# Loading one operand once instead of three times, and earlier in the step, in a two-layer interaction network on Trainium2

## The chip, the cores and the metric

The kernel runs on one core of a Trainium2 chip. The metric is device time in microseconds (us) for one launch. Its engines are PE (matmul; PEld is its weight load), DVE (VectorE), ACT (ScalarE), POOL (GpSimd) and SP (SyncE, which here only issues DMAs). Each engine works through its own instructions in order and waits for the others by semaphores.

## The reference, cut to what matters

For each of 1024 samples, 32 rows of 64 numbers are gathered from 32 tables. Two interaction layers then work on each of the 64 columns by itself, and a small dense tower follows.

```
e = stack(tbl_f[ids[:, f]])                      # 1024 x 32 x 64
out0 = relu(W0 . (e_h * e_m for all h, m) + b0)   # 128 rows, from 32 x 32 products
direct1 = relu(W1 . (out0[:64] * e for all pairs) + b1)   # from 64 x 32 products
z = sum over the 64 columns of [out0[64:], direct1]
y = dense tower of (z, dense_ctx)
```

The first layer is symmetric: the product of rows h and m is the same as that of m and h. So a product of row f with row f + s (mod 32) is needed for shifts s of 0 to 16 only. Shift 16, the *far* one, has 16 distinct products (h with h + 16), and is handled by itself.

## The kernel before, in words

The work is cut into T = 128 steps of 512 columns (4 of the 64 columns for 128 samples). Each step has both layers; layer 0 of step t + 1 is computed during step t. Every engine has a `step(t, par)` function, a loop over pairs of steps (of four steps on SP), and the first and last few steps written out.

What one step needs arrives by a detour through DRAM. ACT picks the step's columns from the gathered rows (`stage_block`), PE turns them, ACT copies them to `turned_x` (`copy_x`), and SP stores them twice into a DRAM scratch `features_by_row` (`store_x`, L230). From there SP loads them back with row shifts: `load_features(slot, part)` in five parts (part 0 is the plain x, two DMAs, L237; parts 1 to 4 are four DMAs each, L244), and on even steps `load_far` (L252) for the far product. All these DMAs are issued by SP on one queue, in the order that SP's `step` writes out. SP's step t loads what step t + 2 needs; before each of the parts 1 to 4 it waits with `wait_product(t, i)` until DVE has made product i of step t, because the buffer is then free.

`load_far(slot)` loads, for the two steps of a pair at once, rows h and rows h + 16 into `far_x` (96 partitions: the same 32 rows three times; two halves). Each of its six DMAs reads through an access pattern whose outermost dimension has the size 2 (the two steps' slots in the scratch), then 16 rows of 512 elements:

```
src = bass.AP(scratch, (2 * slot * F + half * Q // 2) * N,
              [[2 * F * N, 2], [N, Q // 2], [1, N]])
```

POOL multiplies the halves once per pair (`far_product`, L318), ACT rounds the result to fp32r into `far_stack` (`round_far`, L419), POOL overwrites its first 32 rows by what the rounding lost (`far_low`, L322), and PE adds it with one matmul per step (`layer0_far`, L670).

The order on each engine, as far as it is needed here:

- DVE, step t: products 0 and 1 of layer 1 (L537, L540), first product pair of layer 0 for step t + 1 (L522, needs part 1 of step t + 1), product 2, second product pair of layer 0 (L522, needs part 2 of step t + 1), the low part of product 1 (L547), product 3, the accumulation of step t - 1 (L562), products 4, 5, 6, low part of product 4, product 7 (L533), the accumulation of layer 0 (L554).
- POOL, step t: in odd steps first `far_product(t + 1)`; then the low parts of products 0, 2, 3, 5, 6 (L306), with `far_low(t + 1)` after the first of them in odd steps; some gathers for a later group (L310) in between.
- ACT, step t: four small ReLUs (L432) and the roundings of products 0 and 1 to fp32r (L411), in odd steps `round_far(t + 1)` (L419), the staging of step t + 5 (L386), the roundings 2 to 4, `copy_x`, rounding 5, the ReLU of layer 0 (L425), rounding 6, `copy_base` (L404).
- PE, step t: high parts of product 0 (L679, L681), layer 0 of step t + 1 (L664), the low part of product 0 (L688), and so on; it uses POOL's results in order.
- SP, step t: wait for the stores of step t + 3, part 0, wait for product 4, part 1, **in even steps `load_far`**, wait for product 5, part 2, `store_x(t + 4)`, wait for product 6, part 3, wait for product 7, part 4.

Of the kernel before, what the change touches and what calls it, by code (L numbers as in the profile page):

```python
# [6 lines left out]
def cin_tower_program(nc, ids, ident, w0_fwd, w0_rev, w0_far, w1, w1_plain, b1, dense, wt1a, wt1b, bt1, wt2, bt2,  # L7
# [4 lines left out]
    ACT = mybir.ActivationFunctionType  # L12
# [3 lines left out]
    Q = 32  # L16
    F = len(tables)
# [4 lines left out]
    N = ND * P  # L22
# [10 lines left out]
    GATHERED = 16 * F  # L33

    STACK = 3 * Q + 2
    FAR_LOADED = 16 * 6


    POOLED, BYDVE, PLAIN = "low by GpSimd", "low by VectorE", "plain"
# [12 lines left out]
    with ExitStack() as ctx:  # L52
        def sb(name, shape, dt=fp32):
            return ctx.enter_context(nc.sbuf_tensor(name, shape, dt))
# [4 lines left out]
        def sem(name):  # L59
            return ctx.enter_context(nc.semaphore(name))  # L60
# [18 lines left out]
        turned_x = sb("turned_x", [P, 2, P])  # L79
        feat = sb("feat", [P, 2, RT, N])  # L80
        prod0 = sb("prod0", [P, Z0 // 2, 2, N])
        far_x = sb("far_x", [3 * Q, 2, N])
        far = sb("far", [3 * Q, N])
        far_stack = sb("far_stack", [STACK, N], fp32r)
        prod1 = sb("prod1", [P, 2, N])
        full = sb("full", [P, NPOOL, 2, N])
# [34 lines left out]
        scratch = nc.dram_tensor("features_by_row", (4 * 2 * F * N,), fp32)  # L121
# [27 lines left out]
        far_loaded = sem("far_loaded")  # L149
        far_made = sem("far_made")  # L150
        far_rounded = sem("far_rounded")
# [24 lines left out]
        def wait(eng, semaphore, value):  # L176
            if not isinstance(value, int) or value > 0:
                eng.wait_ge(semaphore, value)

        def wait_full(eng, t, i):  # L180

            if i in BY_POOL:
                wait(eng, full_ready, NPOOL * t + BY_POOL.index(i) + 1)
            else:
                wait(eng, full_ps_ready, NDVE * t + BY_DVE.index(i) + 1)
# [7 lines left out]
        def wait_product(eng, t, i):  # L193

            if PAIRS[i][2] == PLAIN:
                wait(eng, prod1_ready, t + 1)
            else:
                wait_full(eng, t, i)
# [7 lines left out]
        def known(t):  # L206
            return isinstance(t, int)
# [3 lines left out]
        @block.sync  # L211
        def _(sp):
            sp.dma_start(ids_sb[:, :], ids).then_inc(ids_loaded, 16)
            sp.dma_start(ident_sb[:, :], ident).then_inc(ident_loaded, 16)
            sp.dma_start(w0_sb[:, :, :], w0_fwd).then_inc(w0_loaded, 16)
            sp.dma_start(w0r_sb, w0_rev).then_inc(w0_loaded, 16)
            sp.dma_start(w0_far_sb[:, :, :, :], w0_far).then_inc(w0_loaded, 16)
            sp.dma_start(b1_sb[:, :], b1).then_inc(b1_loaded, 16)
            sp.dma_start(w1_sb, w1).then_inc(w1_loaded, 16)
            sp.dma_start(w1_plain_sb[:, :, :], w1_plain).then_inc(w1_plain_loaded, 16)  # L220
            sp.dma_start(bt1_sb[:, :], bt1).then_inc(top_loaded, 16)
            sp.dma_start(bt2_sb[:, :], bt2).then_inc(top_loaded, 16)
            sp.dma_start(wt3_sb[:, :], wt3).then_inc(top_loaded, 16)


            def store_x(t, slot):
                wait(sp, x_copied, t + 1)
                for copy in range(2):
                    dst = bass.AP(scratch, (2 * slot + copy) * F * N, [[P, P], [1, P]])
                    sp.dma_start(dst, turned_x[:, slot % 2, :]).then_inc(x_stored, 16)  # L230

            def load_features(slot, part):
                lo, hi = LOADS[part]
                par = slot % 2
                if part == 0:
                    for q in (0, 2):
                        sp.dma_start(feat[Q * q:Q * q + 2 * Q, par, 0, :],  # L237
                                     bass.AP(scratch, 2 * slot * F * N, [[N, 2 * Q], [1, N]]))\
                            .then_inc(feat_loaded[part][par], 16)
                    return  # L240
                for q in range(4):
                    rows = slice(Q * q, Q * q + Q)
                    src = bass.AP(scratch, (2 * slot * F + 4 * (lo - 1) + q) * N, [[N, Q], [4 * N, hi - lo], [1, N]])
                    sp.dma_start(feat[rows, par, lo:hi, :], src).then_inc(feat_loaded[part][par], 16)  # L244

            def load_far(slot):

                for r in range(3):
                    for half in range(2):
                        src = bass.AP(scratch, (2 * slot * F + half * Q // 2) * N,  # L250
                                      [[2 * F * N, 2], [N, Q // 2], [1, N]])
                        sp.dma_start(far_x[Q * r:Q * r + Q, half, :], src).then_inc(far_loaded, 16)  # L252

            for t in range(2):
                store_x(t, t)
                sp.wait_ge(x_stored, 32 * (t + 1))
                for part in range(len(LOADS)):
                    load_features(t, part)
            load_far(0)
            store_x(2, 2)  # L260
            sp.wait_ge(x_stored, 96)
            store_x(3, 3)
            sp.wait_ge(base_ready, 1)

            def step(t, s):

                wait(sp, x_stored, 32 * min(t + 4, T) if known(t) else 32 * (t + 4))
                load_features((s + 2) % 4, 0)  # L270
                wait_product(sp, t, 4)
                load_features((s + 2) % 4, 1)
                if s % 2 == 0:
                    load_far((s + 2) % 4)
                wait_product(sp, t, 5)
                load_features((s + 2) % 4, 2)
                if not (known(t) and t >= T - 4):
                    store_x(t + 4, s)
                wait_product(sp, t, 6)
                load_features((s + 2) % 4, 3)  # L280
                wait_product(sp, t, 7)
                load_features((s + 2) % 4, 4)

            for t in range(4):
                step(t, t)
            with sp.Fori(1, T // 4 - 1) as four:
                for s in range(4):
                    step(four * 4 + s, s)
            step(T - 4, 0)
            step(T - 3, 1)  # L290
            sp.wait_ge(staged, T)
            sp.dma_start(top_a[0:HID, :], dense).then_inc(top_loaded, 16)
            sp.dma_start(wt1a_sb, wt1a).then_inc(top_loaded, 16)
            sp.dma_start(wt1b_sb, wt1b).then_inc(top_loaded, 16)
            sp.dma_start(wt2_sb, wt2).then_inc(top_loaded, 16)
            sp.wait_ge(top_act, 2 * J1 + 2 * J2 + 2)
            sp.dma_start(y.rearrange("b a -> a b"), y_sb).then_inc(stored, 16)
            sp.wait_ge(stored, 16)

        @block.gpsimd  # L300
        def _(pool):
# [12 lines left out]
            def far_product(t):  # L314

                wait(pool, far_loaded, FAR_LOADED // 2 * (t + 2))
                wait(pool, far_split, t)
# [63 lines left out]
        def _(act):  # L381
# [6 lines left out]
            def copy_x(t, par):  # L388
                wait(act, x_turned, t + 1)
                wait(act, x_stored, 32 * (t - 1))  # L390
                if not (known(t) and t < 4):
# [3 lines left out]
                    if par == 0:  # L395
                        wait(act, far_loaded, FAR_LOADED // 2 * (t - 2))
                nc.scalar.activation(turned_x[:, par, :], turn_x, ACT.Copy).then_inc(x_copied, 1)
# [15 lines left out]
            def round_far(t):  # L413

                wait(act, far_made, t + 2)
                wait(act, out0_ready, t)
                if known(t) and t == 0:
                    act.wait_ge(ones_set, 1)
                nc.scalar.activation(far_stack[0:3 * Q, :], far[:, :], ACT.Copy).then_inc(far_rounded, 2)  # L419

            def relu0(t):
                wait(act, out0_ready, t + 1)
# [31 lines left out]
            stage_block(4, 0)  # L454
            copy_base(0, 0)
            round_far(0)
            relu0(0)
            copy_base(1, 1)

            def step(t, par):  # L460
                relu0_swapped(t, 0)
                relu0_swapped(t, 1)
                round_pair(t, 0)
                relu0_swapped(t, 2)
                relu0_swapped(t, 3)
                round_pair(t, 1)
                if par == 1 and not (known(t) and t == T - 1):
                    round_far(t + 1)
                if not (known(t) and t >= T - 5):
                    stage_block(t + 5, 1 - par)  # L470
                round_pair(t, 2)
                round_pair(t, 3)
                round_pair(t, 4)
                if not (known(t) and t >= T - 4):
                    copy_x(t + 4, par)
                round_pair(t, 5)
                if not (known(t) and t == T - 1):
                    relu0(t + 1)
                round_pair(t, 6)
                if not (known(t) and t >= T - 2):  # L480
                    copy_base(t + 2, par)
# [363 lines left out]
```

## Time and profile before

| | |
|---|---|
| median of 3 runs | 2600.66 us (2599.2 to 2600.87) |
| the profiled execution | 2597.36 us, of which the span is 2595.5 us |
| busy share of the span | PE 83%, DVE 76%, POOL 74%, ACT 58% |
| granted TensorE clock, mean | 0.915 of full speed |
| DMA | 356.2 MB, mean 137 GB/s |

The span is the time from the first to the last instruction of one execution; the execution's own time is 1.9 us longer. Busy shares are averages over the whole span. A line number with an engine (DVE L522) names a group of instructions by its line of the program; SPq is SP's queue of DMA issues. A wait is put down to whatever came last; "issue" as its end means that the profile shows no event for it.

### The profile page before, as it was taken

Reading aid. Unit: us, or ns where it says so; the run is one execution under the profiler, and the core shown is the slowest. Engines: PE = TensorE matmul, PEld = TensorE weight load, DVE = VectorE, ACT = ScalarE, POOL = GpSimd, SP = SyncE. Lnnn points to the kernel's source line nnn. Section 1 sums busy time; section 2 is a strip of 40 time slices with the busy share of each in tenths; the row PEclk is TensorE's granted clock in tenths of the full one; section 3 lists DMA queues with packets and bytes.
Section 4 is the critical chain, followed back from the end, with each engine's and each line's share of the span. In section 5 each row is a group of like instructions: output and inputs, shape, how many; then the busy total and the mean of one; then the engine's idle time right before and its main releaser. Section 6 shows DMA issues by size and latency. Waiting matters only on the chain.

```text
span 2595.5 us, 33918 instructions
## 1 busy us (share of the span) xinstructions
PE 2144.6 (83%) x7256; PEld 1427.7 (55%) x7256; DVE 1962.3 (76%) x1818; ACT 1516.7 (58%) x2146; POOL 1931.6 (74%) x1036
## 2 busy tenths in 40 slices
PE   0588888889889889889879889889889889888889
PEld 0355555556556556556556556556556556555555
DVE  2478778778778778778778778778778778877877
ACT  0366556556556556556556556556556556656655
POOL 6478778778778778778778778778778777766763
PEclk9799899898898899899899889899889899889889
DMA  3455555555655655655555555555656556555551
GB/s 90 115 149 140 141 144 140 150 136 139 151 134 142 151 135 143 151 132 144 150 131 145 149 131 146 148 130 149 145 131 157 137 138 152 133 138 146 137 135 36
DMA packets 244528, 356.20 MB, mean 137 GB/s; under 512 B 46575, under 2 KB 79727, under 8 KB 244370
## 3 DMA queue, kind: packets, MB, share of 16 engines
q1 hardware_dynamic: 236306, 347.52, 52.8%
q0 software_dynamic: 8192, 8.40, 1.8%
q14 instruction: 26, 0.21, 0.0%
q8 instruction: 4, 0.07, 0.0%
HBM read 338.96 MB, written 16.78 MB: 137 GB/s over the span
## 4 chain that ended last, share of the span: by engine, by line
issue 25%; DVE 21%; DMA 19%; SPq 15%; PE 11%; POOL 7%; DVEq 2%; ACT 1%; ACTq 0%; POOLq 0%
DMA feat<-features_by_row 15%; SPq L252 8%; SPq L244 7%; POOL low L306 5%; DVE full_ps L540 5%; DVE low L547 4%; DVE full L537 4%; DVE acc L562 3%; DMA far_x<-features_by_row 3%; PE out L688 3%; DVE prod L522 3%; PE out L679 2%; PE out L664 2%; PE out L681 2%; POOL emb L310 1%
## 5 line engine op out<-in xcount | busy, mean ns | idle before, releaser
L306 POOL TENSOR_TENSOR low<-full,high 128x1024 fp32r<-128x1024 f32 x640 | 1522.6, 2391 | 68.6 <-ACT high L411 60.0
L688 PE MATMUL out<-low,w_high 128*128 128x512 f32 x1792 | 626.9, 432 | 362.1 <-POOL low L306 362.1
L411 ACT ACTIVATE high<-full 128x1024 fp32r<-128x1024 f32 x640 | 674.8, 1054 | 327.0 <-DVE full L537 321.2
L679 PE MATMUL out<-high,w_high 128*128 128x512 f32 x1792 | 789.6, 441 | 4.1 <-ACT high L411 4.1
L537 DVE TENSOR_TENSOR full<-hid,feat 128x1024 f32<-128x1024 f32 x640 | 766.9, 1214 | 4.4 <-ACT hid L425 0.5
L522 DVE TENSOR_TENSOR prod<-base,feat 128x1024 f32<-128x1024 f32 x256 | 311.2, 1216 | 584.3 <-DMA feat<-features_by_row 533.5
L681 PE MATMUL out<-high,w_low 128*128 128x512 f32 x1792 | 738.8, 412 | 0.0
L688 PEld LDWEIGHTS out<-low,w_high 128*128 128x128 f32 x1792 | 345.6, 197 | 540.3 <-POOL low L306 416.4
L664 PE MATMUL out<-prod,w_sb 128*128 128x512 f32 x1024 | 534.9, 649 | 16.2 <-DVE prod L522 16.2
L318 POOL TENSOR_TENSOR far<-far_x 96x512 f32<-96x512 f32 x64 | 80.5, 1258 | 511.0 <-issue 454.4
L679 PEld LDWEIGHTS out<-high,w_high 128*128 128x128 f32 x1792 | 355.3, 198 | 117.6 <-issue 22.3
L681 PEld LDWEIGHTS out<-high,w_low 128*128 128x128 f32 x1792 | 355.1, 198 | 112.8 <-issue 30.6
L419 ACT ACTIVATE far_stack<-far 96x512 fp32r<-96x512 f32 x64 | 40.3, 630 | 517.7 <-issue 517.7
L664 PEld LDWEIGHTS out<-prod,w_sb 128*128 128x128 f32 x1024 | 210.2, 217 | 195.7 <-issue 178.2
L411 ACT ACTIVATE high<-full_ps 128x1024 fp32r<-128x1024 f32 x256 | 259.7, 1014 | 93.8 <-DVE full_ps L540 89.3
L540 DVE TENSOR_TENSOR full_ps<-hid,feat 128x1024 f32<-128x1024 f32 x256 | 312.6, 1221 | 0.0
L547 DVE TENSOR_TENSOR low<-full_ps,high 128x1024 fp32r<-128x1024 f32 x256 | 310.1, 1211 | 1.0 <-ACT high L411 1.0
L432 ACT ACTIVATE hid<-out 32x512 f32<-32x512 f32 x512 | 288.0, 562 | 9.5 <-DVE prod L533 0.2
L310 POOL DMA_INDIRECT emb<-in_tbl_dram,ids_now x224 | 217.4, 971 | 35.8 <-issue 20.3
L695 PE MATMUL out<-prod,w_plain_sb 128*128 128x512 f32 x512 | 240.5, 592 | 0.0
L425 ACT ACTIVATE hid<-out 64x512 f32<-64x512 f32 x256 | 145.5, 568 | 31.9 <-PE out L670 28.4
L533 DVE TENSOR_TENSOR prod<-hid,feat 128x1024 f32<-128x1024 f32 x128 | 154.9, 1210 | 0.0
(79 smaller groups left out, 853.6 us busy)
## 6 DMA issues: line engine op xcount, KB each, us to landing
feat<-features_by_row SPq DMA_DIRECT2D x2304, 128.0 KB, 3.3
far_x<-features_by_row SPq DMA_DIRECT2D x384, 64.0 KB
features_by_row<-turned_x SPq DMA_DIRECT2D x256, 64.0 KB, 3.0
emb<-in_tbl_dram,ids_now POOLq DMA_INDIRECT x224, 3.9
full<-in_w_dram SPq DMA_DIRECT2D x1, 1024.0 KB, 8.2
emb<-in_tbl_dram,ids_sb POOLq DMA_INDIRECT x32, 2.4
emb<-in_wt_dram SPq DMA_DIRECT2D x1, 512.0 KB, 5.6
w_sb<-in_w_fwd_dram SPq DMA_DIRECT2D x1, 256.0 KB
```

The lines of the kernel that those rows point to most:

```text
L306: nc.gpsimd.tensor_tensor(low[:, j, :, :], full[:, BY_POOL.index(i), :, :], high[:, j, :, :].bitcast(fp32), op=ALU.subtract).then_inc(low_ ...
L310: nc.gpsimd.indirect_dma_start(emb[:, f, par, :], None, tables[f], bass.IndirectOffsetOnAxis(ap=ids_of_f, axis=0))\
L411: nc.scalar.activation(high[:, j, :, :], src, ACT.Copy).then_inc(high_ready, 1)
L432: last = nc.scalar.activation(hid[1][Q * q:Q * q + Q, :], out0[Q * h:Q * h + Q, :], ACT.Relu)
L522: nc.vector.tensor_tensor(prod0[:, pair, :, :], twice(base[:, :]), feat[:, par, 1 + 2 * pair:3 + 2 * pair, :], op=ALU.mult)\
L537: nc.vector.tensor_tensor(full[:, n, :, :], hidden, partners, op=ALU.mult).then_inc(full_ready, 1)
L540: nc.vector.tensor_tensor(full_ps[:, :, :], hidden, partners, op=ALU.mult)\
L547: nc.vector.tensor_tensor(low[:, j, :, :], full_ps[:, :, :], high[:, j, :, :].bitcast(fp32), op=ALU.subtract).then_inc(low_by_dve, 1)
L664: last = nc.tensor.matmul(out0[:, :], w0_sb[:, 2 * pair + half, :], prod0[:, pair, half, :], start=(pair == 0 and half == 0), stop=False)
L679: nc.tensor.matmul(out1[par][:, :], w1_high[:, j, half, :], high[:, j, half, :], start=(i == 0 and half == 0), stop=False)
L681: nc.tensor.matmul(out1[par][:, :], w1_low[:, j, half, :], high[:, j, half, :], start=False, stop=False)
L688: mm = nc.tensor.matmul(out1[par][:, :], w1_high[:, j, half, :], low[:, j, half, :], start=False, stop=last and half == 1)
```

## The change

SP's `load_far` issues two DMAs (one for each half) instead of six: `far_x` and `far` have 32 partitions instead of 96. Its call moves, in even steps, from behind part 1 (behind the wait for product 4) to behind part 0, ahead of that wait. In step 0 a wait for the first far product is put ahead of it. ACT's `round_far` writes the 32 rows of `far` to the three places of `far_stack` by three activations of 32 x 512 in place of one of 96 x 512. The counts that wait for the far load follow from `FAR_LOADED`.

```diff
-    FAR_LOADED = 16 * 6
+    FAR_LOADED = 16 * 2
...
-        far_x = sb("far_x", [3 * Q, 2, N])
-        far = sb("far", [3 * Q, N])
+        far_x = sb("far_x", [Q, 2, N])
+        far = sb("far", [Q, N])
...
             def load_far(slot):

-                for r in range(3):
-                    for half in range(2):
-                        src = bass.AP(scratch, (2 * slot * F + half * Q // 2) * N,
-                                      [[2 * F * N, 2], [N, Q // 2], [1, N]])
-                        sp.dma_start(far_x[Q * r:Q * r + Q, half, :], src).then_inc(far_loaded, 16)
+                for half in range(2):
+                    src = bass.AP(scratch, (2 * slot * F + half * Q // 2) * N,
+                                  [[2 * F * N, 2], [N, Q // 2], [1, N]])
+                    sp.dma_start(far_x[:, half, :], src).then_inc(far_loaded, 16)
...
                 load_features((s + 2) % 4, 0)
+                if s % 2 == 0:
+                    if known(t) and t == 0:
+                        sp.wait_ge(far_made, 2)
+                    load_far((s + 2) % 4)
                 wait_product(sp, t, 4)
                 load_features((s + 2) % 4, 1)
-                if s % 2 == 0:
-                    load_far((s + 2) % 4)
                 wait_product(sp, t, 5)
...
-                nc.scalar.activation(far_stack[0:3 * Q, :], far[:, :], ACT.Copy).then_inc(far_rounded, 2)
+                for r in range(3):
+                    last = nc.scalar.activation(far_stack[Q * r:Q * r + Q, :], far[:, :], ACT.Copy)
+                last.then_inc(far_rounded, 2)
```

## Rows read from the trace of the kernel before

**Rows 1.** The page: engines, busy us, share of the span, instructions.

```profile
PE 2144.6 (83%) x7256; PEld 1427.7 (55%) x7256; DVE 1962.3 (76%) x1818; ACT 1516.7 (58%) x2146; POOL 1931.6 (74%) x1036
```

**Rows 2.** Waits: engine, line, what ended it, us in total, times, longest.

```profile
DVE prod L522 <- DMA feat<-features_by_row: 533.5, 63, 9.2
ACT far_stack L419 <- issue: 517.7, 64, 19.8
POOL far L318 <- issue: 454.4, 59, 9.3
...
PE out L688 <- POOL low L306: 362.1, 63, 7.5
```

**Rows 3.** Timeline of SP's DMA issues, 1000 to 1050 (start us, us, what).

```profile
1023.41 1.09 SPq L237 DMA_DIRECT2D feat<-features_by_row  x2
1029.63 1.72 SPq L244 DMA_DIRECT2D feat<-features_by_row  x4
1031.40 3.88 SPq L252 DMA_DIRECT2D far_x<-features_by_row  x6
1035.40 1.75 SPq L244 DMA_DIRECT2D feat<-features_by_row  x4
```

**Rows 4.** The page, DMA issues: count, KB each, median us from issue to landing.

```profile
feat<-features_by_row SPq DMA_DIRECT2D x2304, 128.0 KB, 3.3
```

**Rows 5.** Timeline of DVE, 1022 to 1062.

```profile
1037.15 1.22 DVE L522 TENSOR_TENSOR prod<-base,feat 128x1024 f32<-128x1024 f32 x1
...
1047.84 1.22 DVE L522 TENSOR_TENSOR prod<-base,feat 128x1024 f32<-128x1024 f32 x1 [8.35 <-DMA feat<-features_by_row]
```

**Rows 6.** Timeline of POOL, 1022 to 1062.

```profile
1046.02 1.26 POOL L318 TENSOR_TENSOR far<-far_x 96x512 f32<-96x512 f32 x1 [7.42 <-DMA far_x<-features_by_row]
```

**Rows 7.** Stretches: engines, granted clock, DMA share of 16 engines, GB/s.

```profile
1044.00:1046.00 2.00, 0.00 (x0) 0.00 (x0) 0.00 (x0) 0.00 (x0) 0.00 (x0) 1.00 0.22 47
1046.00:1048.00 2.00, 0.00 (x0) 0.00 (x0) 0.16 (x1) 0.64 (x2) 1.98 (x2) 0.99 0.14 41
1048.00:1054.00 6.00, 4.35 (x9) 2.92 (x10) 6.00 (x6) 2.96 (x4) 6.00 (x4) 0.50 0.19 59
1054.00:1064.00 10.00, 10.00 (x37) 6.86 (x36) 9.94 (x10) 9.45 (x15) 9.66 (x6) 0.96 0.99 240
```

**Rows 8.** The same at the start of the run.

```profile
82.00:84.00 2.00, 0.00 (x0) 0.00 (x0) 0.00 (x0) 0.00 (x0) 0.00 (x0) 0.50 0.13 51
```

**Rows 9.** The far transfers' tile: its DMA issues and products, first and last start.

```profile
L252 SPq DMA_DIRECT2D far_x<-features_by_row x384: 583/592/726, 75.6 to 2506.3; - x192
L318 POOL TENSOR_TENSOR far<-far_x x64: 1255/1258/1260, 86.4 to 2518.0; 96x512 f32<-96x512 f32 x64
```

**Rows 10.** Lines of POOL from 400 to 2100 (44 pairs): count, busy, mean, idle.

```profile
L306 POOL TENSOR_TENSOR low<-full,high 128x1024 fp32r<-128x1024 f32 x440 | 1046.6, 2392 | 22.9 <-ACT high L411 18.2 <-POOL ids_now L326 0.9 <-issue 0.2
L310 POOL DMA_INDIRECT emb<-in_tbl_dram,ids_now x175 | 170.0, 971 | 27.0 <-issue 15.2 <-DMA far_x<-features_by_row 5.6 <-PE out L688 0.6
L322 POOL TENSOR_TENSOR far_stack<-far,far_stack 32x512 fp32r<-32x512 f32 x44 | 55.9, 1270 | 0.0
L318 POOL TENSOR_TENSOR far<-far_x 96x512 f32<-96x512 f32 x44 | 55.4, 1258 | 329.4 <-issue 298.8 <-DMA far_x<-features_by_row 30.6
```

**Rows 11.** Timeline of PE, 1016 to 1033.5: one place in two steps.

```profile
1016.70 0.40 PE L679 MATMUL out<-high,w_high 128*128 128x512 f32 x1
...
1032.00 0.40 PE L679 MATMUL out<-high,w_high 128*128 128x512 f32 x1
```

**Rows 12.** Timeline of DVE, 2500 to 2596: first product of two neighbouring steps.

```profile
2530.45 1.23 DVE L537 TENSOR_TENSOR full<-hid,feat 128x1024 f32<-128x1024 f32 x1
...
2545.53 1.23 DVE L537 TENSOR_TENSOR full<-hid,feat 128x1024 f32<-128x1024 f32 x1
```

**Rows 13.** Timeline of ACT, 1022 to 1062: its small activations and the far rounding.

```profile
1037.31 1.14 ACT L432 ACTIVATE hid<-out 32x512 f32<-32x512 f32 x2
...
1047.36 0.63 ACT L419 ACTIVATE far_stack<-far 96x512 fp32r<-96x512 f32 x1 [7.98 <-issue]
```

## The prediction, made before the changed kernel was run

> **What bounds the kernel now.** I read the busy shares first: no engine is busy over 83% [rows 1], and an average like that hides which stage waits. The waits say it: DVE stands still 63 times for the second layer-0 product pair (L522) until features land, 533.5 us in all; ACT stands 517.7 us before the far rounding, POOL 454.4 us before the far product, PE 362.1 us for POOL's low parts [rows 2]. Each is once per pair of steps, so they are faces of one stop. The reader should see that it has two possible causes: late far transfers (POOL, ACT and PE) and a late part 2 of the features (DVE).
>
> SP's queue shows the order: in the even step part 0 is issued at 1023.41, part 1 at 1029.63, then six far DMAs from 1031.40 to 1035.28, then part 2 at 1035.40 [rows 3]. A feature DMA lands 3.3 us after its issue in the median [rows 4]. But DVE, whose first layer-0 pair started at 1037.15, gets part 2 only at 1047.84, over 10 us after the last issue of part 2 [rows 5], and POOL starts the far product at 1046.02, 14.6 us after the first far issue [rows 6].
>
> The DMA share tells why. In a step without far loads the engines are full (0.99, 240 GB/s, from 1054 to 1064). From 1044 to 1048, with everything waiting, the share is only 0.22 and 0.14 [rows 7]; at the start of the run, where little but the far loads is left, it is 0.13 [rows 8]. 0.13 of 16 engines is two engines. So the six far DMAs seem to sit on two engines, and the share of part 2 on those two waits behind them. That is one cause for both waits.
>
> The Trainium skill (DMA: Bandwidth & Descriptors, "Why a DMA increments its semaphore by 16 and not by 1") says that a DMA uses as many engines, up to 16, as divides the outermost sizes of both sides, and the far loads' source has an outermost size of 2; the share of 0.13 agrees, and by it the two DMAs that remain stay on two engines.
>
> **The pair of steps.** The first far product is at 86.4, the last at 2518.0 [rows 9]: 63 intervals of 38.60 us. What would each engine need for a pair, without the stop?
> - POOL: 1046.6 + 170.0 + 55.9 + 55.4 = 1327.9 us of work in 44 pairs, 30.2 each; 27.0 us stand ahead of the gathers, 0.6 each: 30.8. Counting its waits for ACT too (22.9 us, 0.5 each) it is 31.3 [rows 10].
> - PE: the same matmul of two neighbouring steps, with the clock at full, at 1016.70 and 1032.00: 15.30 a step, 30.6 a pair [rows 11].
> - DVE: two neighbouring first products without a stop, 2530.45 and 2545.53: 15.08 a step, 30.2 a pair [rows 12].
>
> So three engines lie within 0.6 us of each other, and POOL comes next as the bound. I take 31.0, between POOL's 30.8 and 31.3, since POOL's waits for ACT come where it has just been set level with DVE by the stop, and should shrink.
>
> **The change, part by part.**
> - *Four of six far DMAs go.* In the loop the six took 14.6 us from first issue to product, 2.4 each; two take about 4.9. SP also saves 4 x 0.6 us of issuing in front of part 2, which SP has to spare.
> - *The far load moves ahead of the wait for product 4.* It is issued right behind part 0, at about 1024.5 on the old clock, not 1031.4. Add 4.9, and even the 3.3 of part 0's own landing: it is there by 1032.7, while POOL wants it at 1038.6 (1046.02 less its wait of 7.42). The far wait of POOL goes with some 6 us to spare. What it is moved past on SP: the wait for product 4 and part 1. Part 1 now queues behind 4.9 us of far bytes on two engines, issued 5 us before it. Part 1 has from 1029.63 to 1037.15, 7.5 us, of which 3.3 are used; I cost this at nothing, and at up to 3.8 us a pair if that cover fails (rival B). Part 2 is issued at 1031.4 and wanted 8.4 us before 1047.84, at 1039.5: 8 us for 3.3.
> - *ACT does three activations for one.* Two 32 x 512 activations take 1.14 us, 0.57 each, in a row where the single far rounding took 0.63 [rows 13]: three cost 1.7, so 1.1 us more per pair. ACT is busy 58%. Behind the rounding on ACT stand the staging and the rounding of product 2; POOL's low part of product 0 (2.4 us) runs meanwhile, longer than the 1.7. Cost nothing; 1.1 us a pair if the cover is gone.
> - *POOL's far product of 32 instead of 96 rows* stays at 1.26: the far low part of 32 rows takes 1.27 [rows 10]. Nothing.
> - *The wait for the first far product* is in step 0 alone; SP's part 1 and all later loads queue behind it, but the first far product started at 86.4, ahead of the step's loads. Nothing; at worst a few us once.
> - *The start.* The first far DMA is issued at 75.6, the product follows at 86.4 [rows 9]. Two issues and one landing (1.2 + 3.3) put it near 80; less 1.1 for the roundings, which no other work covers there, 5 us are won. Bounds: 0 and 6.
>
> **The sum.** 63 x (38.60 - 31.0) = 479, and 5 at the start: 2597.4 (the profiled execution) - 484 = 2113. The median shown is 3.3 above that execution, so about 2117 for the median of runs. With POOL at its bare 30.8 all through and 6 us won at the start: 2102. With 32.5 a pair, the three engines getting in each other's way by 1.5 us: 2211.
>
> **Rivals.**
> - *B: the stop moves to part 1.* For it: part 1 is now behind the far bytes on two engines, and it is wanted 2.3 us sooner than part 2. If the two DMAs drained no faster than the six (14.6 us from 1024.5, to 1039.1, and 1.8 more for the features behind them, as between POOL's start and DVE's), part 1 would come at 1040.9, 3.8 us late: 63 x 3.8 = 239 above the forecast, 2356. Against: a third of the bytes. At half of that effect it is about 2235. The Trainium skill (the same page, "Queues, rings and completion order") says that each DMA engine takes its descriptors in ring order; by that rule part 1 does wait behind the far load, whatever the wait costs, and the late part 2 here agrees.
> - *C: PE becomes the bound at a low clock.* After today's stop the granted clock is 0.50 from 1048 to 1054 and 0.96 over the next ten [rows 7]: 6.8 us at the 1.2 GHz level, which costs PE 3.4 us. If small waits for POOL kept that drop in every pair, PE would need 34.0: 63 x 3.0 = 189 more, 2306. Against: PE's wait ahead of the drop is 5.7 us in the mean (362.1 over 63 [rows 2]), and from 1054 on, with PE busy throughout, the clock came back.
> - *D: slower.* The features would be late by the load of all 16 engines (0.99 in a step), not by two of them. Then the stop stays, and ACT's three activations lie in it, ahead of the roundings for which POOL and PE wait: 63 x 1.1 = 69 more, 2670. It decides if the share in the stop were near 1; it is 0.14 to 0.22, which speaks against it.
> - *E: nothing changes.* As D, with the activations hidden: 2600.
>
> **Chances.** Forecast (30.8 to 32.5 a pair) 0.75; B 0.10; C 0.07; D 0.03; E 0.02; other partial remains of the stop, 2230 to 2500, 0.03. The range is the forecast's with the mild half of B: 2095 to 2235, which leaves out some 0.2. Against 2600.66, a change of 0.2% (5 us) is about what a measurement of this kernel can tell: faster 0.95, same 0.02, slower 0.03.
>
> **What would show it.** Right: the far product is not preceded by a wait; L522's wait for features is gone; far products about 31 us apart; POOL, PE and DVE each busy over 95% within the loop; granted clock near 1.0 throughout; 17 MB (64 x 4 x 64 KB) less moved. Wrong: L522 waits for the first layer-0 pair (B); the clock falls to 0.5 with POOL's waits small (C); POOL or ACT stands behind the three activations; the stop is there though the far data is early.

## The result, and the profile after

The changed kernel takes 2093.55 us in the median of 4 runs (2092.83 to 2093.69) against 2600.26 for the kernel before: a ratio of 0.8051, with a 95% interval of 0.8037 to 0.8065. It is faster by 507 us. The forecast was 2117 and the range 2095 to 2235, so the direction and the mechanism held, and the time lies 1.5 us below the range.

The page of the changed kernel, its busy shares and its DMA packets:

```profile
PE 2003.9 (96%) x7256; PEld 1350.5 (65%) x7256; DVE 1968.2 (94%) x1818; ACT 1577.4 (75%) x2274; POOL 1932.4 (92%) x1036
...
DMA packets 235824, 339.43 MB, mean 162 GB/s; under 512 B 46063, under 2 KB 79215, under 8 KB 235666
```

PE has risen from 83% to 96%, DVE from 76% to 94% and POOL from 74% to 92% of the span [rows 1]. 356.20 - 339.43 = 16.8 MB less are moved, the four far DMAs of 64 KB that are left out in each of 64 loads.

Its waits (engine, line, what ended them, us in total, times, longest):

```profile
ACT far_stack L421 <- POOL far L319: 116.8, 55, 15.3
...
ACT turned_x L398 <- DMA feat<-features_by_row: 78.8, 65, 1.3
...
DVE prod L525 <- ACT base L405: 52.2, 1, 52.2
...
PEld out L691 <- POOL low L307: 35.8, 107, 0.8
...
DVE low L550 <- ACT high L412: 24.3, 52, 1.6
```

DVE's second layer-0 pair (L522 before, L525 now) waited 533.5 us for features [rows 2]. Now the only wait left at this line is the one of 52.2 us at the start, for `copy_base`. PE's weight loads wait 35.8 us for POOL in all. ACT waits 116.8 us for the far product: its order reaches the far rounding before POOL gets there, not because the data is late.

SP's queue in one even step:

```profile
1013.71 1.09 SPq L237 DMA_DIRECT2D feat<-features_by_row  x2
1014.85 1.34 SPq L251 DMA_DIRECT2D far_x<-features_by_row  x2
1020.76 3.60 SPq L244 DMA_DIRECT2D feat<-features_by_row  x8
```

The far load stands right behind part 0 and 4.6 us ahead of the next issue (from 1016.19 to 1020.76); before, it stood between part 1 and part 2 [rows 3].

The far transfers' tile, and POOL's far products of two neighbouring pairs, first in a stretch with gathers, then in one without (the last twenty steps or so have no gathers):

```profile
L251 SPq DMA_DIRECT2D far_x<-features_by_row x128: 615/648/726, 76.1 to 2000.0; - x128
L319 POOL TENSOR_TENSOR far<-far_x x64: 1252/1296/1318, 82.4 to 2013.5; 32x512 f32<-32x512 f32 x64
```

```profile
1063.09 1.31 POOL L319 TENSOR_TENSOR far<-far_x 32x512 f32<-32x512 f32 x1
...
1093.88 1.30 POOL L319 TENSOR_TENSOR far<-far_x 32x512 f32<-32x512 f32 x1
```

```profile
1829.89 1.29 POOL L319 TENSOR_TENSOR far<-far_x 32x512 f32<-32x512 f32 x1
...
1860.50 1.29 POOL L319 TENSOR_TENSOR far<-far_x 32x512 f32<-32x512 f32 x1
```

The products start at 82.4 and end at 2013.5, where they stood at 86.4 and 2518.0 [rows 9]: 30.65 us an interval in place of 38.60. With gathers a pair takes 30.79, without them 30.61. (Of the 63 intervals the first takes 25.25 us; the 53 after it, with gathers, have the median 30.78; then comes one of 27.63, in which the gathers stop, and the last eight have the median 30.61. The expectations below count 52 and ten.) That is POOL's bare need in the one case and twice PE's 15.30 in the other.

The loop from 400 to 1650 (busy us of PE, PEld, DVE, ACT, POOL, then granted clock, DMA share, GB/s), and POOL's lines in it:

```profile
400.00:1650.00 1250.00, 1248.38 (x4544) 844.00 (x4543) 1225.86 (x1137) 983.38 (x1415) 1220.21 (x655) 1.00 0.70 170
```

```profile
L307 POOL TENSOR_TENSOR low<-full,high 128x1024 fp32r<-128x1024 f32 x406 | 965.8, 2397 | 4.0 <-ACT high L412 0.9
L311 POOL DMA_INDIRECT emb<-in_tbl_dram,ids_now x163 | 158.2, 970 | 25.8 <-issue 18.7 <-PE out L691 6.8
L319 POOL TENSOR_TENSOR far<-far_x 32x512 f32<-32x512 f32 x41 | 53.2, 1298 | 0.0
L323 POOL TENSOR_TENSOR far_stack<-far,far_stack 32x512 fp32r<-32x512 f32 x40 | 51.6, 1290 | 0.0
```

PE is busy for 1248.4 of 1250 us and at full clock. POOL has 4.0 us of waits ahead of its 406 low parts, and 25.8 us ahead of the gathers, 0.16 each, as before [rows 10]. Two engines are full at once, and DVE is at 98%.

### The profile page after: what moved, and what is told of

It is laid out like the page before. It is cut to its first block, busy times and chain, and to the rows that moved or that the text cites. A ratio compares the mean times of both kernels' runs of the same rounds, so it can differ in the third digit from the quotient of the medians.

```text
span 2091.9 us, 33730 instructions
## 1 busy us (share of the span) xinstructions
PE 2003.9 (96%) x7256; PEld 1350.5 (65%) x7256; DVE 1968.2 (94%) x1818; ACT 1577.4 (75%) x2274; POOL 1932.4 (92%) x1036
## 2 busy tenths in 40 slices
DMA packets 235824, 339.43 MB, mean 162 GB/s; under 512 B 46063, under 2 KB 79215, under 8 KB 235666
## 4 chain that ended last, share of the span: by engine, by line
PE 82%; POOL 7%; issue 4%; DVE 3%; ACT 1%; DMA 1%; SPq 1%; DVEq 0%; ACTq 0%; POOLq 0%
PE out L667 18%; PE out L691 18%; PE out L682 17%; PE out L684 17%; PE out L698 9%; POOL low L307 3%; POOL emb L311 3%; PE out L673 1%; DVE full L540 1%; SPq L244 1%; ACT high L412 1%; DVE prod L525 1%; PE base L658 1%; DVE emb L573 1%; DVE full_ps L543 0%
## 5 line engine op out<-in xcount | busy, mean ns | idle before, releaser
L682 PE MATMUL out<-high,w_high 128*128 128x512 f32 x1792 | 761.7, 425 | 4.2 <-ACT high L412 4.2
L412 ACT ACTIVATE high<-full 128x1024 fp32r<-128x1024 f32 x640 | 664.9, 1048 | 115.6 <-DVE full L540 112.8
L684 PE MATMUL out<-high,w_low 128*128 128x512 f32 x1792 | 708.9, 396 | 0.0
L667 PE MATMUL out<-prod,w_sb 128*128 128x512 f32 x1024 | 484.3, 596 | 16.3 <-DVE prod L525 16.3
L691 PEld LDWEIGHTS out<-low,w_high 128*128 128x128 f32 x1792 | 334.2, 189 | 170.9 <-issue 60.1
L682 PEld LDWEIGHTS out<-high,w_high 128*128 128x128 f32 x1792 | 338.1, 189 | 111.2 <-issue 18.0
L684 PEld LDWEIGHTS out<-high,w_low 128*128 128x128 f32 x1792 | 337.3, 188 | 105.2 <-issue 30.6
L525 DVE TENSOR_TENSOR prod<-base,feat 128x1024 f32<-128x1024 f32 x256 | 310.9, 1215 | 52.2 <-ACT base L405 52.2
L667 PEld LDWEIGHTS out<-prod,w_sb 128*128 128x128 f32 x1024 | 185.9, 191 | 164.2 <-issue 141.2
L421 ACT ACTIVATE far_stack<-far 32x512 fp32r<-32x512 f32 x192 | 120.8, 629 | 118.3 <-POOL far L319 116.8
L698 PEld LDWEIGHTS out<-prod,w_plain_sb 128*128 128x128 f32 x512 | 97.0, 189 | 72.5 <-issue 61.2
```

What stands on the lines that cost most here:

```text
L412: nc.scalar.activation(high[:, j, :, :], src, ACT.Copy).then_inc(high_ready, 1)
L525: nc.vector.tensor_tensor(prod0[:, pair, :, :], twice(base[:, :]), feat[:, par, 1 + 2 * pair:3 + 2 * pair, :], op=ALU.mult)\
L667: last = nc.tensor.matmul(out0[:, :], w0_sb[:, 2 * pair + half, :], prod0[:, pair, half, :], start=(pair == 0 and half == 0), stop=False)
L682: nc.tensor.matmul(out1[par][:, :], w1_high[:, j, half, :], high[:, j, half, :], start=(i == 0 and half == 0), stop=False)
L684: nc.tensor.matmul(out1[par][:, :], w1_low[:, j, half, :], high[:, j, half, :], start=False, stop=False)
L691: mm = nc.tensor.matmul(out1[par][:, :], w1_high[:, j, half, :], low[:, j, half, :], start=False, stop=last and half == 1)
```

## The experiments

Each ratio is to the kernel before on the same chip. That took 2599.37 us for the count, the place and the engines alone and for the three activations alone, 2601.05 us for the three more activations and for the cuts on POOL and PE, and 2597.48 us for the two kernels with four far DMAs and for the last cut.

**The count alone.** Two far DMAs and three activations, with the load left at its old place.

```diff
                 load_features((s + 2) % 4, 0)
-                if s % 2 == 0:
-                    if known(t) and t == 0:
-                        sp.wait_ge(far_made, 2)
-                    load_far((s + 2) % 4)
                 wait_product(sp, t, 4)
                 load_features((s + 2) % 4, 1)
+                if s % 2 == 0:
+                    load_far((s + 2) % 4)
```

> Two far DMAs and three activations, but the far load left at its old place, behind part 1. Theory (the six far DMAs share two of the 16 DMA engines, and part 2 waits behind them there): two of them drain in about 4.9 us, so part 2, issued right behind, lands near 1036.3 + 1.8 = 1038.1 on the clock of the kernel before, ahead of 1039.5 when DVE wants it. The stop goes without the move: 2090 to 2115 us. Rival (the early place is what counts): the stop shrinks only with the count, to about a third of 8.47 us, 63 x 2.8 = 178 above the changed kernel, some 2270 us.

Measured: 2161.2 us, ratio 0.8310 (0.8296 to 0.8323), between the two. The waits of DVE for features, SP's queue in an even step, and the stop on DVE in it:

```profile
DVE prod L523 <- DMA feat<-features_by_row: 102.0, 63, 2.4
```

```profile
1023.40 1.71 SPq L244 DMA_DIRECT2D feat<-features_by_row  x4
1025.17 1.35 SPq L251 DMA_DIRECT2D far_x<-features_by_row  x2
1026.64 1.74 SPq L244 DMA_DIRECT2D feat<-features_by_row  x4
```

```profile
1034.95 1.22 DVE L523 TENSOR_TENSOR prod<-base,feat 128x1024 f32<-128x1024 f32 x1 [1.68 <-DMA feat<-features_by_row]
```

A stop of 102.0 / 63 = 1.6 us is left. Part 2 is issued by 1028.38 and reaches DVE at 1034.95, 6.6 us later, about double the usual landing [rows 4]. The count alone brings 438 of the 507 us; the place is worth the other 68, if the two DMAs are as they are.

**The place alone.** Six far DMAs and one activation, the load at the new place.

```diff
                 load_features((s + 2) % 4, 0)
+                if s % 2 == 0:
+                    if known(t) and t == 0:
+                        sp.wait_ge(far_made, 2)
+                    load_far((s + 2) % 4)
                 wait_product(sp, t, 4)
                 load_features((s + 2) % 4, 1)
-                if s % 2 == 0:
-                    load_far((s + 2) % 4)
```

> Six far DMAs and one activation as before, but the load at the new place, behind part 0. Theory (two engines): they hold these two for 14.6 us, from about 1024.5 to 1039.1, and part 1 comes behind them, 3.8 us after DVE wants it; the stop moves to the first layer-0 pair: 63 x 3.8 = 240 above the changed kernel, about 2330 us (2290 to 2400). Rival (the early place is what counts): about 2095 to 2110 us.

Measured: 2311.37 us, ratio 0.8893 (0.8878 to 0.8907), as the theory had it. DVE's waits for features, the stop, and three stretches of 2 us, two right after the far issue and one within the stop (columns as in [rows 7]):

```profile
DVE prod L524 <- DMA feat<-features_by_row: 241.4, 61, 5.1
```

```profile
1036.12 1.23 DVE L524 TENSOR_TENSOR prod<-base,feat 128x1024 f32<-128x1024 f32 x1 [3.71 <-DMA feat<-features_by_row]
```

```profile
1020.00:1022.00 2.00, 2.00 (x7) 0.97 (x6) 2.00 (x3) 0.74 (x1) 1.97 (x2) 1.00 0.61 146
1022.00:1024.00 2.00, 2.00 (x9) 1.30 (x8) 2.00 (x3) 0.92 (x1) 1.40 (x1) 1.00 0.13 41
...
1034.00:1036.00 2.00, 1.41 (x6) 0.80 (x5) 0.00 (x0) 1.36 (x3) 2.00 (x2) 1.00 0.99 207
```

The stop has moved to the *first* layer-0 pair, which needs part 1, and lasts 241.4 / 61 = 4.0 us; the second pair follows without one. From 1022 to 1024, with only far data on its way, the DMA share is 0.13 again. In the stop itself it is 0.99: by then the later parts are on their way too, and they fill the other engines. This is rival B at its full price, with six DMAs in place of two: part 1, issued behind the far bytes, is now late, as part 2 was.

**The engines alone.** The six far loads with all their bytes at the old place, cut so that each DMA's outermost size is 16.

```diff
                 for r in range(3):
                     for half in range(2):
-                        src = bass.AP(scratch, (2 * slot * F + half * Q // 2) * N,
-                                      [[2 * F * N, 2], [N, Q // 2], [1, N]])
-                        sp.dma_start(far_x[Q * r:Q * r + Q, half, :], src).then_inc(far_loaded, 16)
+                        for step in range(2):
+                            src = bass.AP(scratch, (2 * (slot + step) * F + half * Q // 2) * N,
+                                          [[N, Q // 2], [1, N]])
+                            lo = Q * r + Q // 2 * step
+                            sp.dma_start(far_x[lo:lo + Q // 2, half, :], src).then_inc(far_loaded, 16)
```

> The kernel before with the same 384 KB of far data at the old place, but each DMA cut in two by step, so that its outermost size is 16 rows in place of 2 (twelve DMAs of 32 KB). Theory (two engines): spread over all engines the far bytes take under 2 us, the DMA share never rests at 0.13, and the twelve issues put part 2 off by some 5.5 us, to a landing near 1040.2 against 1039.5: a stop of up to 1 us is left, 2095 to 2165 us. Rival (the bytes, or the number of far DMAs, hold part 2 up): no faster than before, 2600 us or more.

Measured: 2167.59 us, ratio 0.8340 (0.8326 to 0.8354), 3 us over the theory's upper end. DVE's waits for features, SP's queue in an even step, the DMA share while it issues the far load, and the stop on DVE:

```profile
DVE prod L524 <- DMA feat<-features_by_row: 100.6, 59, 2.3
```

```profile
1024.55 1.72 SPq L244 DMA_DIRECT2D feat<-features_by_row  x4
1026.31 5.51 SPq L254 DMA_DIRECT2D far_x<-features_by_row  x12
1031.95 1.75 SPq L244 DMA_DIRECT2D feat<-features_by_row  x4
```

```profile
1028.00:1030.00 2.00, 2.00 (x10) 1.63 (x9) 1.94 (x3) 1.95 (x3) 1.91 (x1) 1.00 0.38 87
1030.00:1032.00 2.00, 2.00 (x8) 1.19 (x7) 2.00 (x2) 1.60 (x3) 1.91 (x2) 1.00 0.43 81
```

```profile
1035.97 1.23 DVE L524 TENSOR_TENSOR prod<-base,feat 128x1024 f32<-128x1024 f32 x1 [1.56 <-DMA feat<-features_by_row]
```

With the same bytes at the same place and *twice* the DMAs, the stop falls from 8.5 to 100.6 / 59 = 1.7 us. The share is 0.38 and 0.43 while the far bytes go out, not 0.13. What is left is SP's own time: twelve issues take 5.51 us, part 2 is issued from 1031.95 to 1033.70, and DVE has it 2.3 us later, where the kernel before took 10.7 (from 1037.15 to 1047.84 [rows 3, 5]). So neither the bytes nor the number of DMAs made the stop, but the two engines that took them. The Trainium skill (DMA: Bandwidth & Descriptors, "Why a DMA increments its semaphore by 16 and not by 1") says that the outermost sizes of both sides set how many engines a DMA uses; the shares of 0.13 and this run agree with it.

**The engines, without the issues.** The two far DMAs cut in four by step in the same way, once at the old place and once at the new one; the new one reads, against the changed kernel:

```diff
                 for half in range(2):
-                    src = bass.AP(scratch, (2 * slot * F + half * Q // 2) * N,
-                                  [[2 * F * N, 2], [N, Q // 2], [1, N]])
-                    sp.dma_start(far_x[:, half, :], src).then_inc(far_loaded, 16)
+                    for step in range(2):
+                        src = bass.AP(scratch, (2 * (slot + step) * F + half * Q // 2) * N,
+                                      [[N, Q // 2], [1, N]])
+                        lo = Q // 2 * step
+                        sp.dma_start(far_x[lo:lo + Q // 2, half, :], src).then_inc(far_loaded, 16)
```

> One far load of 128 KB at the old place, behind part 1 (as in the run with two DMAs there, 2161 us, with a stop of 1.6 us left per pair), but as four DMAs of 16 rows, so that they spread over all engines; SP issues for 1.8 us ahead of part 2 in place of 1.35. Theory (what is left of the stop is part 2 standing behind the far bytes on two engines): the stop goes, 2093 to 2105 us. Rival (what is left is SP's issuing ahead of part 2): the stop grows by the 0.45 us, 2160 to 2190 us.

Measured: 2091.54 us, ratio 0.8051 (0.8039 to 0.8064), 1.5 us below the expected stretch. The far tile of this run:

```profile
L253 SPq DMA_DIRECT2D far_x<-features_by_row x256: 419/420/431, 75.3 to 2005.4; - x128
L319 POOL TENSOR_TENSOR far<-far_x x64: 1251/1298/1324, 79.5 to 2010.8; 32x512 f32<-32x512 f32 x64
```

No wait of DVE for features is left, although SP issues 0.45 us more ahead of part 2 than in the run with two DMAs there. So the 1.6 us left there were part 2 standing behind far bytes on two engines, and with the load spread its place no longer matters, as the next run shows.

> The changed kernel with its two far DMAs cut into four that spread over all engines. Theory (in the changed kernel no transfer is waited for; POOL sets most pairs at 30.78 us): no change in the loop, at most 1 us at the start, 2091 to 2095 us. Rival (the two loaded engines still cost time, through ACT's wait for features ahead of its copy of the turned block, 78.8 us in all): up to 79 less.

Measured: 2091.85 us, ratio 0.8052 (0.8041 to 0.8063). ACT's wait for features before its copy is still 81.8 us in all. By the ratios, both spread versions are level with the changed kernel; nothing in this study beats it with the whole computation done.

**Three activations alone**, in the kernel before.

```diff
-                nc.scalar.activation(far_stack[0:3 * Q, :], far[:, :], ACT.Copy).then_inc(far_rounded, 2)
+                for r in range(3):
+                    rows = slice(Q * r, Q * r + Q)
+                    last = nc.scalar.activation(far_stack[rows, :], far[rows, :], ACT.Copy)
+                last.then_inc(far_rounded, 2)
```

> The kernel before with its six far DMAs, and only the rounding by three activations of 32 rows. Theory (covered by POOL's low part of product 0): 2595 to 2605 us, no change. Rival (the rounding lies in the stop, ahead of what POOL and PE wait for): 63 x 1.1 to 1.3 = 69 to 82 more, about 2670 us.

Measured: 2602.38 us, ratio 1.0008 (0.9999 to 1.0018): no change, so rival D's price is not paid.

**Three more activations**, in the changed kernel, to find where their cover ends.

```diff
+                for r in range(3):
+                    nc.scalar.activation(spare[Q * r:Q * r + Q, :], far[:, :], ACT.Copy)
                 for r in range(3):
                     last = nc.scalar.activation(far_stack[Q * r:Q * r + Q, :], far[:, :], ACT.Copy)
```

> The changed kernel with three more activations of 32 x 512 into an unused tile ahead of the three far roundings, 1.9 us more on ACT per pair. Theory (the cover is POOL's low part of product 0: 2.35 us against 1.9 for three): six take 3.8, POOL then waits about 1.5 us before the far low part in each of the 52 pairs that POOL sets: 80 more, 2160 to 2185 us. Rival (ACT, busy 75%, has room anyway): 2092 to 2098 us.

Measured: 2185.7 us, ratio 0.8404 (0.8391 to 0.8417), 92 us over the changed kernel and 0.7 us above the expected stretch. ACT's three roundings in the changed kernel, and two waits of this run from 400 to 1650:

```profile
1002.44 1.91 ACT L421 ACTIVATE far_stack<-far 32x512 fp32r<-32x512 f32 x3 [1.90 <-POOL far L319]
```

```profile
DVE low L553 <- ACT high L413: 87.0, 39, 2.4
...
POOL far_stack L324 <- ACT far_stack L424: 65.2, 39, 1.7
```

Three roundings take 1.91 us and POOL's low part 2.35, so the cover has 0.4 us to spare. (In the last eight pairs, without gathers, POOL does wait 0.7 us for the far rounding, 5.9 us in all; this costs nothing, since PE sets those pairs.) With six, POOL waits 65.2 / 39 = 1.7 us for them in each pair. DVE waits too, 2.2 us a pair, since the roundings of later products stand behind on ACT.

**What sets the new time.** Two cuts, alone and together, in the changed kernel, each of which leaves out a part of the computation: POOL's far low part on 8 of 512 columns, and PE's plain product without its second half.

```diff
-                nc.gpsimd.tensor_tensor(far_stack[0:Q, :], far[0:Q, :],
-                                        far_stack[0:Q, :].bitcast(fp32), op=ALU.subtract).then_inc(far_split, 2)
+                nc.gpsimd.tensor_tensor(far_stack[0:Q, 0:8], far[0:Q, 0:8],
+                                        far_stack[0:Q, 0:8].bitcast(fp32), op=ALU.subtract).then_inc(far_split, 2)
...
-                for half in range(2):
+                for half in range(1):
                     mm = nc.tensor.matmul(out1[par][:, :], w1_plain_sb[:, half, :], prod1[:, half, :],
```

> The changed kernel with POOL's low part of the far product cut from 512 to 8 columns (that part is left out), about 1.0 us less for POOL per pair. Theory (in the pairs with gathers POOL sets the time at 30.78 us, PE stands 0.2 below at 30.6): those 52 pairs fall to PE's 30.6, the rest stay: 2082 to 2087 us, 7 to 11 less than the changed kernel. Rival (PE alone sets it): no change, 2092 to 2095 us. Rival (POOL has a lead over all): 52 x 1.0 = 52 less, 2042 us.

> The changed kernel with the second half of PE's plain product left out: one matmul, 0.86 us, less per step on PE. Theory (POOL sets the pairs with gathers at 30.78; PE only the ten without, at 30.61, with DVE next at 30.16): 10 x 0.4 = 4 less, 2088 to 2092 us. Rival (PE alone sets the time): 128 x 0.5 to 0.86 = 60 to 110 less.

> The changed kernel with both cuts: the far low part on 8 columns and the plain product's second half left out. Theory (the third engine, DVE, stands at 30.16 a pair): 52 x 0.6 + 10 x 0.45 = 36 less than the changed kernel, 2055 to 2062 us, and DVE without waits. Rival (something else, ACT's order or the DMAs, stands just under 30.6): 2075 us or more.

Measured: 2081.4 us with less on POOL (ratio 0.8002, 0.7992 to 0.8013; 12 us below the changed kernel), 2087.48 with less on PE (0.8027, 0.8016 to 0.8038; 6 below), 2075.18 with both (0.7978, 0.7967 to 0.7989; 18 below). The first far product and the last, over 63 intervals, in these three kernels in this order:

```profile
L319 POOL TENSOR_TENSOR far<-far_x x64: 1253/1300/1326, 82.1 to 2001.3; 32x512 f32<-32x512 f32 x64
```

```profile
L319 POOL TENSOR_TENSOR far<-far_x x64: 1252/1292/1324, 81.7 to 2007.3; 32x512 f32<-32x512 f32 x64
```

```profile
L319 POOL TENSOR_TENSOR far<-far_x x64: 1252/1294/1312, 82.1 to 1995.2; 32x512 f32<-32x512 f32 x64
```

Each cut alone gives what the theory says, within 1 us: with less on POOL the pairs with gathers fall from 30.78 to 30.57 us in the median and those without stay at 30.61; with less on PE those without fall to 30.15 and those with gathers stay, at 30.76. So POOL holds the one kind and PE the other. Together they give half of the 36 us: the pairs with gathers stand at 30.55, where less on PE has brought next to nothing. The rival's "something else" is there, at the edge of its bound, and the run with less on POOL alone cannot tell it from PE. The ACT and DVE rows of the kernel with both cuts name it:

```profile
1025.45 1.91 ACT L421 ACTIVATE far_stack<-far 32x512 fp32r<-32x512 f32 x3 [2.61 <-POOL far L319]
```

```profile
1030.53 1.22 DVE L550 TENSOR_TENSOR low<-full_ps,high 128x1024 fp32r<-128x1024 f32 x1 [0.71 <-ACT high L412]
```

ACT waits 2.61 us for the far product, rounds for 1.91, and only then comes to products 2, 3 and 4; DVE waits 0.71 us for the last of these. Such waits come 50 times in this run, 17.7 us in all: 0.35 in the mean, not 0.7 as the expectation below has it. This is about what separates 30.55 from DVE's 30.16. One more cut tests that: the rounding done once in place of three times, on top of both.

```diff
-                for r in range(3):
+                for r in range(1):
                     last = nc.scalar.activation(far_stack[Q * r:Q * r + Q, :], far[:, :], ACT.Copy)
```

> The kernel with both cuts (PE's plain half, POOL's far low part on 8 columns; 2075.2 us) and the far rounding done once in place of three times (the other two places keep ones), 1.3 us less for ACT per pair. Theory (at 30.4 a pair ACT's rounding was the bound: the far product on POOL, three activations, then the roundings of products 2 to 4, for which DVE's low part waits 0.7 us a pair): DVE is left at 30.16 without waits, 2056 to 2063 us. Rival (SP or the DMAs): 2075 us, no change.

Measured: 2052.16 us, ratio 0.7897 (0.7887 to 0.7908), 23 below the kernel with two cuts and 4 below the expected stretch. Its far products, and two of DVE's lines from 400 to 1650 (busy and mean, then idle before):

```profile
L319 POOL TENSOR_TENSOR far<-far_x x64: 1252/1294/1317, 82.0 to 1972.4; 32x512 f32<-32x512 f32 x64
```

```profile
L540 DVE TENSOR_TENSOR full<-hid,feat 128x1024 f32<-128x1024 f32 x415 | 497.3, 1214 | 2.6
...
L550 DVE TENSOR_TENSOR low<-full_ps,high 128x1024 fp32r<-128x1024 f32 x166 | 201.1, 1211 | 0.0
```

DVE no longer waits for ACT, and an interval takes 30.16 us in the median (30.01 in the mean, since the first is short): this is DVE's own pace, 2 x 15.08 a pair [rows 12]. So four limits lie within 0.6 us: POOL at 30.78, PE at 30.6, ACT's order around the far rounding at 30.55, DVE at 30.16.

## Why the prediction was right in its mechanism, and which step of its sum failed

- *One stop with one cause, six far DMAs on two engines*: right, and shown from three sides: by the count (2161), by the place (2311, the stop moves to what stands behind), by the spread (2168, and 2092 without the extra issues).
- *The share in the stop, against rival D*: right in its conclusion, but the rows named for it show only the end of the stop. The share of 0.22 and 0.14 is that of 1044 to 1048; DVE stood from 1039.5 to 1047.8, and until 1044 the engines were full. SP's issues at that time and the stretch (columns as in [rows 7]):

```profile
1038.20 3.69 SPq L244 DMA_DIRECT2D feat<-features_by_row  x8
```

```profile
1038.00:1044.00 6.00, 5.07 (x17) 2.82 (x15) 1.50 (x2) 1.38 (x2) 0.60 (x1) 1.00 1.00 222
```

These are parts 3 and 4, issued behind part 2. So the share alone did not exclude D; the run with the same bytes spread over all engines does.
- *The move costs part 1 nothing*: right. DVE has no wait for features.
- *Three activations cost nothing*: right as the sum has it, with 0.4 us of cover left. They take 1.91 us, not 1.7. They do not come free of consequence: with POOL and PE cut, they hold DVE up.
- *Next come POOL at 30.8, PE at 30.6, DVE at 30.2*: all three were right to within 0.05 us (30.78, 30.61, 30.16). For POOL some of this is luck. The 1327.9 us of the rows count time twice in which POOL's records overlap (it was busy for 1320.75 us there), some 0.2 us a pair; slower instructions (the far product takes 1.30 us, not 1.26) and 0.1 us of waits make up for it.
- *63 x 31.0 for the loop*: this is the step that failed, a term of the right kind with the wrong size. It stood at 1953 us, and the 63 intervals took 2013.5 - 82.4 = 1931.1, 22 us less. Three things in it were off, by 9.6, 5.7 and 6.6 us.
- *First, the surcharge.* 31.0 was taken between 30.8 and 31.3 for POOL's waits ahead of its low parts, 22.9 us in 44 pairs before, 0.5 each [rows 10]; some 0.2 were expected to stay. They are now 4.0 us in 40 pairs, 0.1 each, and the 53 pairs with gathers take 30.82 us in the mean: 53 x 0.18 = 9.6 us.
- *Second, the first interval.* It is shorter than the others, since POOL makes the first far product ahead of the loop and has one step's work behind it, not two. It ended before the change at 118.40, and after it at 107.65. The row of the kernel before, then two of the changed kernel:

```profile
118.40 1.26 POOL L318 TENSOR_TENSOR far<-far_x 96x512 f32<-96x512 f32 x1 [7.91 <-issue]
```

```profile
82.40 1.25 POOL L319 TENSOR_TENSOR far<-far_x 32x512 f32<-32x512 f32 x1 [21.67 <-DMA far_x<-features_by_row]
...
107.65 1.30 POOL L319 TENSOR_TENSOR far<-far_x 32x512 f32<-32x512 f32 x1
```

It took 32.0 us and now takes 25.25, where 31.0 were counted: 5.7 us.
- *Third, the last nine intervals.* Without gathers the last eight intervals take PE's 30.6 us, and in the one ahead of them (27.63) POOL moves ahead until it waits for ACT. Together they took 272.4 us, where 9 x 31.0 = 279 were counted: 6.6 us.
- *Start and end*: the first far product comes at 82.4, 4.0 us sooner and not 5 (it was put near 80); the span behind the last one is 78.4 us, not 77.5. Together +2 us. The 3.3 us between the profiled execution and the median, which the sum added, are not there in the changed kernel (2093.69 profiled, 2093.55 median): 3 us. 2117 - 22 + 2 - 3 = 2094, the measured time.
- *The low end, 2095*: it stood 7 us under the sum with POOL's 30.8 "all through" (2102). Neither the surcharge alone (2107) nor the other slips alone (2103) would have left the range; together they did.
- *Rival C, a low clock*: not seen; the granted clock is 0.996 over the run and 1.00 in the loop, and PE has no long wait left.

## What to carry to other kernels

When several engines stop at one point once per iteration, look for a transfer that lands late: here part 2 was there 10.7 us after its last issue, where the median landing takes 3.3. Then look at the DMA share while only the suspected transfer is on its way: 0.13, near 2/16, meant here that it sat on two engines, and that everything issued behind it on the same queue had a part on those two. In the stop itself the share can mislead, since later transfers fill the other engines (1.00 from 1038 to 1044 before the change). What helped here was to cut such a transfer so that its outermost size is 16, or to make it small; once it was cut, where it stood in the queue no longer mattered. And where a stop goes, the next bound can be taken from each engine's bare need per iteration without a surcharge, as it held here (a kernel with fewer buffers was not tried); count the iterations that differ (the first, those without gathers) by themselves.

## What the runs showed of the hardware that was not expected

- Six DMAs of 64 KB with an outermost size of 2 took 14.6 us [rows 3, 6], and the features issued right behind them were there 10.7 us after their last issue; with the same bytes in twelve DMAs of 32 KB and an outermost size of 16 it was 2.3 us.
- Three 32 x 512 activations from one tile to another take 1.91 us, 0.64 each and with no overlap, while two that read PE's output took 1.14 together [rows 13].
- PE could be busy for 1248.4 of 1250 us at full clock, with POOL and DVE at 98% beside it, at little loss: POOL's low parts took 2397 ns against 2392 before, its far product 1298 ns against 1258.
